# Graph attention with residual and normalisation: first x block in quarters, a later issue of Q's first block, two dummy products, last rows stored in more pieces

## The diff under test

The first x block is loaded in four quarters in place of one quarter, one quarter and one half. SyncE waits for the second half of K's first weight block before it issues Q's first block and the eight transfers behind it. Two dummy products follow the first copy in place of four. The last tile but one is normalised in two halves and stored in two; the last tile's first 720 columns are normalised and stored as 384 and 336.

```diff
-X_PARTS = [range(1), range(1, C // 2), range(C // 2, C)]
+X_PARTS = [range(c, c + 1) for c in range(C)]
-WARM, WARM_ON = 12, 4
+WARM, WARM_ON = 12, 2
@@
+        LAST_PARTS = [slice(0, 384), slice(384, LAST_CUT)]
+        ROW_HALVES = [slice(0, H), slice(H, 2 * H)]
@@ sync
             first_w(1)
             first_x(2)
+            first_x(3)
+            sp.wait_ge(w_first[1], 16)
             load_w(Q, A11, q_p1_raw, q_p1_landed)
             load_w(K, A12, w_raw[REGION[K][A12]], a12_landed)
             sp.dma_start(x_raw21[:, :, :], x_t[1, 0]).then_inc(x21_landed, 16)
@@
-            for t in range(LAST):
+            for t in range(LAST - 1):
                 sp.wait_ge(normed, t + 1)
@@
-            sp.wait_ge(half_normed, 1)
-            sp.dma_start(out[LAST, :, :LAST_CUT], rows[LAST][:, :LAST_CUT]).then_inc(rows_stored, 16)
-            sp.wait_ge(rows_stored, 16 * (ROW_TILES + 1 + PAIRED_ROWS))
+            for n, cols in enumerate(ROW_HALVES):
+                sp.wait_ge(normed, LAST + n)
+                sp.dma_start(out[LAST - 1, :, cols], rows[LAST - 1][:, cols]).then_inc(rows_stored, 16)
+
+            for n, cols in enumerate(LAST_PARTS):
+                sp.wait_ge(half_normed, n + 1)
+                sp.dma_start(out[LAST, :, cols], rows[LAST][:, cols]).then_inc(rows_stored, 16)
+            sp.wait_ge(rows_stored, 16 * (ROW_TILES + 3 + PAIRED_ROWS))
@@ scalar: normalise(t)
-                r = rows[t][:, LAST_CUT:] if t == LAST else rows[t][:, :]
-                nc.scalar.activation(r, r, ACT.Identity, bias=shift[:, t:t + 1], scale=rstd[:, t:t + 1]).then_inc(normed, 1)
+                for cols in ROW_HALVES if t == LAST - 1 else [slice(LAST_CUT, 2 * H)] if t == LAST else [slice(0, 2 * H)]:
+                    r = rows[t][:, cols]
+                    nc.scalar.activation(r, r, ACT.Identity, bias=shift[:, t:t + 1], scale=rstd[:, t:t + 1]).then_inc(normed, 1)
@@
-            act.wait_ge(normed, ROW_TILES)
+            act.wait_ge(normed, ROW_TILES + 1)
@@ vector
-            nc.vector.tensor_scalar(rows[LAST][:, :LAST_CUT], rows[LAST][:, :LAST_CUT], mean_var[:, LAST, 0:1], rstd[:, LAST:LAST + 1], ALU.subtract, ALU.mult)\
-                .then_inc(half_normed, 1)
+            for cols in LAST_PARTS:
+                part = rows[LAST][:, cols]
+                nc.vector.tensor_scalar(part, part, mean_var[:, LAST, 0:1], rstd[:, LAST:LAST + 1], ALU.subtract, ALU.mult)\
+                    .then_inc(half_normed, 1)
```

## The computation

```python
# x: (128, 64, 1024) f32; adj: (128, 64, 64) int32; three weights of (1024, 1024) f32
def _L0_gnn_ref(feature, graph, weight, wq, wk):
    output = jnp.einsum('bni,io->bno', feature, weight)
    q = jnp.einsum('bni,io->bno', feature, wq)
    k = jnp.einsum('bni,io->bno', feature, wk)
    alpha = jnp.einsum('bno,bmo->bnm', q, k)
    alpha = jnp.maximum(alpha, 0.0) * (graph != 0).astype(alpha.dtype)
    alpha = jax.nn.softmax(alpha, axis=1)
    return jnp.einsum('bnm,bmo->bno', alpha, output)

x = _layernorm(x + _L0_gnn_ref(x, adj, weight, wq, wk), axis=-1)
```

## Where the time went without the edit

| what | us |
|---|---|
| time, median of 3 runs (lowest, highest) | 269.72 (269.11, 295.58) |
| the profiled execution's own time | 269.14 |
| its span on the slowest core, core 4 | 267.4 |
| spans of the 8 cores | 265.5 to 267.4 |
| PE busy | 259.0 (97% of the span) |
| DVE busy | 158.5 (59%) |
| ACT busy | 90.5 (34%) |

### Its profile

How to read it: one execution, slowest core, us unless ns; L and a number is a source line. 1 busy time by engine, 2 the same in 40 slices (tenths; PEclk the granted TensorE clock), 3 DMA queues, 4 the chain that set the end, 5 groups by cost and what they waited for, 6 DMA issues and landing times.

```text
span 267.4 us, 3282 instructions; the slowest of 8 cores (265.5 to 267.4 us)
## 1 busy us (share of the span) xinstructions
PE 259.0 (97%) x1378; PEld 210.6 (79%) x1378; DVE 158.5 (59%) x171; ACT 90.5 (34%) x96; POOL 13.8 (5%) x20
## 2 busy tenths in 40 slices
PE   8999999999999999999999999999999999999990
PEld 6878887888888888888888878788888688688760
DVE  0445999999847849532030545277862707199782
ACT  1548037450443202215154020315043333406232
POOL 0000000000000000000000100000040000037010
PEclk9999999999999999999999999999999999999996
DMA  6999950040422530003041314002250503403716
GB/s 83 239 324 347 363 216 0 2 157 1 157 70 89 184 130 2 0 1 125 34 157 22 137 20 179 0 2 67 89 146 18 153 10 146 144 17 78 235 78 238
DMA packets 6046, 29.83 MB, mean 112 GB/s; under 512 B 784, under 2 KB 912, under 8 KB 3728
## 3 DMA queue, kind: packets, MB, share of 16 engines
q1 hardware_dynamic: 5888, 29.47, 34.1%
q10 hardware_dynamic: 144, 0.16, 0.2%
HBM read 25.43 MB, written 4.19 MB: 111 GB/s over the span
## 4 chain that ended last, share of the span: by engine, by line
PE 79%; DVE 7%; DMA 6%; SPq 2%; issue 1%; ACT 1%; POOLq 0%; POOL 0%; DVEq 0%
PE psum L323 73%; DMA x_raw<-x_t 6%; PE psum L355 3%; DVE w_raw L656 3%; DVE x_op L656 2%; PE psum L374 1%; SPq L257 1%; PE psum L388 1%; PE psum L396 1%; DVE t_raw L653 1%; DVE x_sum L656 1%; SPq L248 1%; DVE k_s_lo L656 1%; ACT x_op L530 1%; SPq L253 0%
## 5 line engine op out<-in xcount | busy, mean ns | idle before, releaser
L323 PE MATMUL psum<-x_op,w_hi 128*128 128x512 f32 (+1 forms) x452 | 139.0, 389 | 0.2 <-DVE x_op L656 0.2
L323 PEld LDWEIGHTS psum<-x_op,w_hi 128*128 128x128 f32 x452 | 83.8, 188 | 18.7 <-DVE x_op L656 1.5
L323 PE MATMUL psum<-w_hi,x_op 128*128 128x512 f32 (+1 forms) x240 | 71.5, 382 | 0.0
L530 ACT ACTIVATE w_hi<-w_raw 128x2048 fp32r<-128x2048 f32 (+1 forms) x23 | 38.7, 1689 | 87.2 <-PE psum L323 61.6
L656 DVE TENSOR_TENSOR w_lo<-w_raw,w_hi 128x2048 fp32r<-128x2048 f32 x17 | 38.9, 2290 | 47.4 <-ACT w_hi L530 47.0
L323 PE MATMUL psum<-x_op,w_lo 128*128 128x512 f32 x160 | 62.3, 389 | 0.0
L323 PEld LDWEIGHTS psum<-w_hi,x_op 128*128 128x128 f32 x240 | 44.0, 188 | 11.1 <-issue 3.1
L323 PE MATMUL psum<-w_lo,x_op 128*128 128x512 f32 (+1 forms) x120 | 45.0, 375 | 0.0
L323 PEld LDWEIGHTS psum<-x_op,w_lo 128*128 128x128 f32 x160 | 30.0, 188 | 6.2
L323 PEld LDWEIGHTS psum<-w_lo,x_op 128*128 128x128 f32 x120 | 22.6, 188 | 4.1
L656 DVE TENSOR_TENSOR w_raw<-w_raw,w_raw 128x2048 f32<-128x2048 f32 x9 | 20.6, 2287 | 0.2
(11 more groups left out here) (62 smaller groups left out, 161.7 us busy)
## 6 DMA issues: line engine op xcount, KB each, us to landing
w_raw<-w_q SPq DMA_DIRECT2D x5, 1024.0 KB, 5.5
w_raw<-w_v SPq DMA_DIRECT2D x5, 1024.0 KB, 5.4
w_raw<-w_k SPq DMA_DIRECT2D x4, 1024.0 KB, 17.0
x_raw<-x_t SPq DMA_DIRECT2D x2, 1024.0 KB, 21.7
rows<-x SPq DMA_DIRECT2D x8, 256.0 KB, 4.5
rows<-x SPq DMA_DIRECT2D x4, 512.0 KB, 4.7
out<-rows SPq DMA_DIRECT2D x8, 256.0 KB, 3.7
out<-rows SPq DMA_DIRECT2D x3, 512.0 KB, 3.2
```

Source lines behind the costliest of these rows:

```text
L323: step = nc.tensor.matmul(dst[:, cols], left, right, start=first and (wp, xp) == PASSES[0], stop=last and (wp, xp) == PASSES[-1], skip_gro ...
L530: return nc.scalar.activation(dst, src, ACT.Copy)
```

## On the chip

Change in run time: +0.32%.

The changed kernel took 270.25 us (median of 9 executions), the kernel before 269.72 us beside it: a ratio of 1.0032, 95% interval 1.0017 to 1.0048. That is 0.9 us slower (0.0032 of 269.7 us), small but clear of noise. Medians are over all executions; ratios, counts of executions and averages over them leave out those in which a die ran disturbed.

A forecast was written before the change was run, and what follows sets the result against it. The prediction took the waits from the second x block through VectorE's work to P6 as setting the end: about 269.4 us, plus 0.5 at P6, minus 0.1 to 0.2 at the tail, gives 269.8 us, range 268.7 to 270.8 us.

The forecast's parts named there:

- The head start of TensorE: At the head, fewer dummies and x quarters: TensorE gains some 0.5 us, which turns into a longer wait at P6.
- the stall at 16 us: At the first x block's half, the weight load idles 0.39 us before 16.23 us; in quarters that stall goes.
- The blocks behind the wait: Second x block, issued after 13 us instead of 7.71 us, lands 0 to 1 us later, likely 0.5 us.
- the queue would run dry: Transfer queue behind SyncE's new wait: empty for some tenths of a microsecond, most of the delay being absorbed.
- The sum: Whole kernel: about 269.4 us, 0.5 later at P6, 0.1 to 0.2 back at the tail, giving 269.8 us.
- this chain: Second x block landed at 25.07 us, its copy, then twenty microseconds of VectorE work until P6 starts at 45.40 us.
- The tail: End of the kernel: ScalarE's last store left alone, smaller pieces in front give at most 0.2 us.
- bad case: Q's first block or second x block lands several microseconds late, TensorE stands still: 275.5 us; over 2% slower, chance 0.02.
- The two other explanations: For the loss: stores in more pieces at the end, or quarters slowing the queue; 0.6 to 1.0 us without the wait.

## Review

### Why the prediction was right, and what it missed

The forecast was no change by the 2% measure, 269.8 us, range 268.7 to 270.8 us, with a small loss as the likeliest case. Measured were 270.25 us and a ratio of 1.0032 (1.0017 to 1.0048). The main cause of the measured loss is SyncE's new wait for K's second weight half: with the wait taken out and all else of the change kept, the kernel took 269.26 us against 269.11 us of the kernel before (ratio 0.9998), and with the wait alone added to the kernel before it took 272.23 against 269.11 us (1.0126), on another occasion 272.00 against 269.95 us (1.0090).

That the time fell inside the range is in part luck. The same kernel measured again took 271.61 us against 269.95 us (ratio 1.0075, 1.0034 to 1.0115), above the upper end of the range, and the wait alone cost 2 to 3 us, where 0.5 us was forecast for it. The mechanism was right; how much its size changes from one occasion to the next was not foreseen.

- **The head start of TensorE would not be seen in the end.** Right for the cores that set the time, not for all. The first real products began at 10.02 us on average over the eight cores, 0.43 us earlier than before (forecast 0.25 us), and the stall at 16 us went. On the slowest core TensorE then waited 1.22 and 0.67 us for VectorE at P6, against 0.20 and 0.68 us on the slowest core before. (P6 is the third of K's seven products; VectorE builds its operand from three x blocks, behind 18.3 us of work, not twenty, that begins with the second x block.) On core 2, where TensorE's first wait for VectorE at P6 was 0.33 us before and after, it started 1.29 us earlier, was 1.30 us ahead at P6, and the span fell by 1.6 us.
- **The blocks behind the wait would land 0 to 1 us later, likely 0.5 us, and move the end by as much.** Right in mechanism, and on this occasion in size. ScalarE started on the second x block at 24.75 us on average over the cores, before at 24.30 us; on the latest core at 25.98 us, before at 25.10 us. When the same kernel was measured again, the average was 25.38 us, and 25.36 us with the wait alone. That the queue would run dry for some tenths of a microsecond was too little: over all cores the DMA engines were busy 0.71 of the time from 11 to 15 us, before all of it, which makes an estimate of some 1.2 us of missing transfer time (on the slowest core 0.62 of the time, some 1.5 us). P6 got going 0.93 us later there than on the slowest core before, and the slowest span grew from 267.4 us to 268.4 us. Those 0.93 us are not all through the second x block: on that core the chain ran through a block of K's weights that stands behind the same wait.
- **The sum used one delay, for the cores that this chain binds.** This step was too simple. The average core lost 0.4 us in the two profiles (266.35 to 266.77 us), the slowest 1.0 us, and three cores gained. With the wait neighbours drift apart: with the wait alone their spans differed by 2.9 us on average, without it by 0.8 us.
- **The tail would give back 0.1 to 0.2 us.** Wrong: the smaller stores alone left the time as it was (ratio 1.0005, 0.9993 to 1.0018).
- **The clock was left out.** With the wait alone, on the slowest core TensorE stood still for 1.79, 1.22 and 0.67 us around P6, its granted clock fell to 0.53 from 47 to 50 us, and the same 294 products took 68.21 us, not 67.07 us. Stalls of 1.86, 1.22 and 0.67 us on another core of the same execution were followed by no fall. A core with a mean clock as low as that one's (below 0.988) came in 5 of 6 executions of that kernel and in none of 33 of the kernel before; the changed kernel had none in 8 executions when it was first measured and 2 in 8 when it ran again (271.61 against 269.95 us). The prediction's bad case, 275.5 us, needed several microseconds of lateness; 274.57 us was measured once, with such a fall.

The two other explanations fell: the stores in more pieces and the load in quarters cost nothing, as the kernel with both and without the wait shows (269.26 against 269.11 us). Nor are they seen to help: the wait with the quarters took 271.79 us, the wait alone 272.00 us, the whole change 271.61 us, side by side.

Why neighbours drift apart is argued, not shown by a run. After the change one core of every pair ended 1.3 to 3.2 us ahead of its neighbour, and their rates in a stretch differ before too (275 and 408 GB/s). What the traces show is an order: in the six profiles of kernels with the wait, the core that was let through first had the shorter span in 23 of 24 pairs, and in the one exception the two were let through 0.02 us apart. The likely reason is that the first core fills the memory both use, while its neighbour still waits. The Trainium skill, HBM Reference, Specifications, says that the two cores of a domain share its bandwidth, with about 358 GB/s for each when both stream; these traces come near that size (331 and 347 GB/s on two neighbours from 15 to 20 us before, 290 and 336 after). That the neighbours counted here are such a pair is taken from their uneven rates, not shown otherwise.

### What to carry to other kernels

A wait put in front of a full transfer queue, so that earlier transfers land sooner, cost twice here: the queue ran dry, and neighbouring cores drifted apart, so that the slowest lost more than the average (3.3 against 0.9 us with the wait alone). One profile of one core shows the first; the second is seen only in the list of all cores' spans. Before holding back a transfer, follow the chain of waits to the transfer that feeds it; if that stands behind the wait, the gain in front can be lost. A loss of this kind should be measured on more than one occasion: it was 0.3% on one and 0.75% on the other for the same kernel. A stall that lengthens on TensorE can cost its own length and then a stretch at the lower clock, so read the granted clock behind each new stall.

### What was not expected of the hardware

- The transfers behind the wait were issued right when it ended, but the DMA engines were not full again for some time: on core 0 the wait ended at 11.6 us, and the share from 11 to 15 us was 0.62.
- With the DMA engines busy again, the rate stayed lower for a while: over the eight cores 307 GB/s from 20 to 26 us after, 344 GB/s before, at a busy share of 1.01 and 1.00. No run here says why.
- Nearly equal stalls at P6 (1.79 and 1.86 us, then 1.22 and 0.67 us on both) were followed by a granted clock of 0.53 on one core and of 1.00 on the other in one execution.
- Two idle gaps of 0.91 and 0.94 us around two dummies were followed by a granted clock of 0.50 from 11 to 13 us on one core, and one gap of 2.08 us behind two dummies by the same on a core of another profile. Of the four profiles with two dummies, these two showed such an early fall, of the five with four dummies none. The Trainium skill, TensorE: Matmul & The Clock Gate, Part 1, says that the gate, which follows how busy TensorE has been, passes either half or all of the clock's pulses. The stretches read here agree: 0.50 and 1.00, and 0.53 over a stretch that can hold both.
